# GRU weights in six transfers, warm-up from one constant, and a rearranged last stage

**Profile.** How to read it: one execution, slowest core, us unless ns; L and a number is a source line. 1 busy time by engine, 2 the same in 40 slices (tenths; PEclk the granted TensorE clock), 3 DMA queues, 4 the chain that set the end, 5 groups by cost and what they waited for, 6 DMA issues and landing times.

```text
span 491.5 us, 33340 instructions
## 1 busy us (share of the span) xinstructions
PE 473.2 (96%) x14670; PEld 367.6 (75%) x14670; DVE 384.2 (78%) x1709; ACT 207.6 (42%) x1004; POOL 99.8 (20%) x521
## 2 busy tenths in 40 slices
PE   7899999999999999999999999999999999999897
PEld 6566767777777777777777877777677777877676
DVE  2666668777888789887888779888898778887775
ACT  2233334444444434444444444454444444444341
POOL 1221222222222222222222222222222222222100
PEclk9999999999999999999999999999999999999999
DMA  4122220000000000000000000000000000000000
GB/s 150 57 69 71 77 80 4 5 5 15 17 4 6 15 26 4 5 4 16 26 5 5 4 26 15 5 4 15 26 4 7 4 16 15 5 4 16 15 0 23
DMA packets 8259, 10.68 MB, mean 22 GB/s; under 512 B 1329, under 2 KB 6705, under 8 KB 8114
## 3 DMA queue, kind: packets, MB, share of 16 engines
q1 hardware_dynamic: 8114, 8.55, 5.6%
HBM read 7.50 MB, written 1.05 MB: 17 GB/s over the span
## 4 chain that ended last, share of the span: by engine, by line
PE 85%; DVE 12%; issue 2%; ACT 0%; POOL 0%; POOLq 0%; DVEq 0%
PE ps_r L745 19%; PE ps_z L745 11%; PE ps_hn L740 10%; PE ps_gu L815 8%; PE ps_moe L838 7%; PE ps_gu L811 7%; PE ps_r L723 6%; PE ps_gu L895 5%; PE ps_gi L769 3%; DVE ps_hn L523 2%; DVE ps_hn L508 2%; DVE ps_r L505 2%; DVE ps_r L518 2%; PE ps_z L723 2%; DVE hid L534 2%
## 5 line engine op out<-in xcount | busy, mean ns | idle before, releaser
L415 ACT ACTIVATE cand_mul<-ps_r 128x8 f32<-128x8 f32 x256 | 47.1, 184 | 194.9 <-DVE ps_r L505 194.0
L376 POOL TENSOR_TENSOR hist<-hid,ones 128x8 f32<-128x8 f32 x256 | 53.0, 207 | 362.7 <-DVE hid L534 362.7
L505 DVE STREAM_TRANSPOSE ps_r<-ps_r 128x64 f32<-128x64 f32 x256 | 67.5, 264 | 72.8 <-PE ps_r L745 70.9
L745 PE MATMUL ps_r<-w_hh,hid 128*8 128x64 f32 x4096 | 106.4, 221 | 10.3 <-DVE hid L534 9.6
L745 PE MATMUL ps_z<-w_hh,hid 128*32 128x64 f32 x4096 | 110.4, 224 | 0.7 <-issue 0.6
L740 PE MATMUL ps_hn<-w_hh,hid 128*4 128x64 f32 x4096 | 104.5, 219 | 0.9 <-issue 0.5
L745 PEld LDWEIGHTS ps_r<-w_hh,hid 128*8 128x8 f32 x4096 | 61.0, 94 | 49.8 <-DVE hid L534 36.1
L745 PEld LDWEIGHTS ps_z<-w_hh,hid 128*32 128x32 f32 x4096 | 88.4, 142 | 0.9 <-issue 0.8
L740 PEld LDWEIGHTS ps_hn<-w_hh,hid 128*4 128x4 f32 x4096 | 69.0, 87 | 2.2 <-issue 0.7
L508 DVE STREAM_TRANSPOSE ps_hn<-ps_hn 128x64 f32<-128x64 f32 x256 | 67.9, 265 | 1.5 <-PE ps_hn L740 1.1
L523 DVE STREAM_TRANSPOSE ps_hn<-ps_z 128x64 f32<-128x64 f32 x256 | 67.9, 265 | 1.1 <-ACT ps_z L418 1.1
(11 more groups left out here) (117 smaller groups left out, 433.7 us busy)
## 6 DMA issues: line engine op xcount, KB each, us to landing
gate_up<-in_gu SPq DMA_DIRECT2D x8, 256.0 KB, 2.7
x_pre<-in_x_c SPq DMA_DIRECT2D x8, 128.0 KB, 2.0
down<-in_dn SPq DMA_DIRECT2D x8, 128.0 KB, 2.3
x_res<-in_x_c SPq DMA_DIRECT2D x8, 128.0 KB, 2.1
out_c<-out_sb SPq DMA_DIRECT2D x8, 128.0 KB, 1.9
w_hh<-in_w_hh SPq DMA_DIRECT2D x1, 768.0 KB, 5.6
w_ih<-in_w_ih SPq DMA_DIRECT2D x1, 512.0 KB, 4.1
w_ih<-in_w_ih SPq DMA_DIRECT2D x1, 256.0 KB, 4.1
```

The lines of the kernel that those rows point to most:

```text
L505: nc.vector.transpose(turned_r[:, :], ps_r[:, 0:BLOCK]).then_inc(r_turned, 1)
L745: last = nc.tensor.matmul(gate_round(ps, quad, steps), hid_in_round(s, k, steps), gate_cols(w_hh, k, gate, quad), start=False, stop=True, ...
```

**Timings so far.**

| what | before |
|---|---|
| median of 3 runs | 493.69 us |
| the profiled execution's own time | 493.27 us |
| its span | 491.5 us |
| TensorE (PE) busy | 473.2 us, 96% |
| VectorE (DVE) busy | 384.2 us, 78% |
| ScalarE (ACT) busy | 207.6 us, 42% |
| granted TensorE clock | 1.0 of full speed |
| chain that ended last | PE 85%, DVE 12%, issue 2% |

**Reference program.**

```python
def cell(h, x):                       # 256 steps in sequence, L0 condition
    gi = x @ W_ih + b_ih
    gh = h @ W_hh + b_hh
    r = sigmoid(i_r + h_r); z = sigmoid(i_z + h_z)
    n = tanh(i_n + r * h_n)
    return (1.0 - z) * n + z * h

# L0: shared expert + 8 experts, top 2 by sigmoid
x = x + L0_ffn(L0_cond(cond_2048, x))
# L1: depthwise causal convolution of 4 taps, then 8 experts of width 16, softmax, top 2
x = x + L1_ffn(L1_cond(x, cond_2048[:, None, :], b))
```

**Patch.**

1. The load of `w_ih` goes from two transfers to three (r, z, n) and that of `w_hh` from one to three (r, n, z), each with its own semaphore; the input products of chunk 0 wait by gate, as do the products of the first GRU step.
2. GpSimd makes `ones` first, and the warm-up products read only `ones`, so they wait for one constant and not for all five.
3. Chunk 6's last transpose and its two `up1` products move from the stage before the last to the start of the last stage. For this chunk 7 gets its own `x1_last`, and its projection goes to the bank `ps_gi`. Chunk 6's sum into `out_sb` follows chunk 7's convolution.
4. The warm-up products in the last stage go from 6 and 7 to 4 and 5.
5. Chunk 7's result is computed by halves from two banks and stored in two transfers.

```diff
-            sp.dma_start(w_ih[:, :, 0:2 * D], w_ih_d[:, :, 0:2 * D]).then_inc(loaded_in_rz, 16)
-            sp.dma_start(w_ih[:, :, 2 * D:G3], w_ih_d[:, :, 2 * D:G3]).then_inc(loaded_in_n, 16)
-            sp.dma_start(w_hh[:, :, :], w_hh_d).then_inc(loaded_gru, 16)
+            for gate, loaded in ((0, loaded_in_r), (1, loaded_in_z), (2, loaded_in_n)):
+                cols = slice(D * gate, D * (gate + 1))
+                sp.dma_start(w_ih[:, :, cols], w_ih_d[:, :, cols]).then_inc(loaded, 16)
+            for gate, loaded in ((0, loaded_r), (2, loaded_n), (1, loaded_z)):
+                cols = slice(D * gate, D * (gate + 1))
+                sp.dma_start(w_hh[:, :, cols], w_hh_d[:, :, cols]).then_inc(loaded, 16)
...
+                if moe1 and c - 2 == CHUNKS - 1:
+                    for half in range(HALVES):
+                        sp.wait_ge(out_ready, c - 1 + half)
+                        sp.dma_start(out_c[c - 2][:, half * P:(half + 1) * P], out_sb[:, half, :]).then_inc(stored, 16)
...
+            nc.gpsimd.memset(ones[:, :, :], 1.0).then_inc(pool_const, 1)
             nc.gpsimd.memset(ident[:, :], 0.0).then_inc(pool_const, 1)
             nc.gpsimd.memset(before[:, :, :], 1.0).then_inc(pool_const, 1)
-            nc.gpsimd.memset(ones[:, :, :], 1.0).then_inc(pool_const, 1)
...
+                        if step == 0 and q == CHUNKS - 1:
+                            copy_gated(CHUNKS - 2)
+                        if step == 19 and not ends_late(q):
+                            copy_gated(q)
...
+            def result(q):
+                if q == CHUNKS - 1:
+                    dve.wait_ge(stored, 16 * q)
+                    for half in range(HALVES):
+                        dve.wait_ge(moe1_summed, q + 1 + half)
+                        nc.vector.tensor_tensor(out_sb[:, half, :], (ps_moe1, ps_t)[half][:, 0:P],
+                                                x1_last[:, half, CARRY:CARRY + P], ALU.add).then_inc(out_ready, 1)
...
+                if s == 0 and q == CHUNKS - 1:
+                    turn_gated(CHUNKS - 2)
+                    for half in range(HALVES):
+                        up(CHUNKS - 2, half)
+                if s == 19 and not ends_late(q):
+                    turn_gated(q)
+                if s in (20, 22) and not ends_late(q):
+                    up(q, (20, 22).index(s))
...
+            def up(q, half):
+                if half == 0:
+                    pe.wait_ge(gated1_c_ready, q + 1)
+                split = q == CHUNKS - 1
+                into = ps_t[:, 0:P] if split and half == 1 else ps_moe1[:, half * P:(half + 1) * P]
+                last = nc.tensor.matmul(into, up1[:, half * P:(half + 1) * P], gated1_c[:, :],
+                                        start=(half == 0 or split), stop=True, skip_group_check=True)
+                if split or half == HALVES - 1:
+                    last.then_inc(moe1_summed, 1)
...
-            LONE_WARM_UPS = {7: 6, 18: 7}
+            LONE_WARM_UPS = {7: 4, 18: 5}
...
+            pe.wait_ge(pool_const, 1)
+            for _ in range(WARM_UPS):
+                nc.tensor.matmul(ps_gu[:, 0:D], ones[:, 0, :], ones[:, :, :], start=True, stop=True)
             pe.wait_ge(pool_const, POOL_CONSTS)
-            for _ in range(WARM_UPS):
-                keep_warm()
             pe.wait_ge(biases_ready, BIASES)
             pe.wait_ge(cleared, CLEARS)
             for col in range(COLS):
                 bias_part(ps_gi, col)
-            pe.wait_ge(loaded_in_rz, 16)
-            for j in range(PRE_PARTS):
-                pre_rz(0, j)
+            for loaded, parts in ((loaded_in_r, (0, 4, 1, 5)), (loaded_in_z, (2, 6, 3, 7))):
+                pe.wait_ge(loaded, 16)
+                for j in parts:
+                    pre_rz(0, j)
             pe.wait_ge(loaded_in_n, 16)
```

More of the change, by code:

```diff
@@ L103, in build @@
         hidden0_c = [sb(f"hidden0_c_{i}", [P, P]) for i in range(2)]
+        x1_last = sb("x1_last", [P, HALVES, CARRY + P])
         y = sb("y", [P, HALVES, P])
@@ L133, in build @@
         ps_moe1 = bank("ps_moe1", [P, 512])
-        loaded_gru = sem("loaded_gru")
-        loaded_in_rz = sem("loaded_in_rz")
+        loaded_r = sem("loaded_r")
+        loaded_n = sem("loaded_n")
+        loaded_z = sem("loaded_z")
+        loaded_in_r = sem("loaded_in_r")
+        loaded_in_z = sem("loaded_in_z")
         loaded_in_n = sem("loaded_in_n")
@@ L293, in moe1_step, with ends_late, proj_bank, x1_of @@
             return s - 6 if moe0 and not gru else s
+        def ends_late(q):
+            return q == CHUNKS - 2
+        def proj_bank(q):
+            return ps_gi if q == CHUNKS - 1 else ps_moe1
+        def x1_of(q):
+            return x1_last if q == CHUNKS - 1 else x1
         def turned_bank(u, gru):
@@ L344, in run @@
                       .then_inc(x_res_loaded, 16)
-                if moe1:
+                if moe1 and c - 2 == CHUNKS - 1:
+                    for half in range(HALVES):
+                        sp.wait_ge(out_ready, c - 1 + half)
+                        sp.dma_start(out_c[c - 2][:, half * P:(half + 1) * P], out_sb[:, half, :]).then_inc(stored, 16)
+                elif moe1:
                     sp.wait_ge(out_ready, c - 1)
@@ L350, in _ @@
             iterations(run)
-            sp.wait_ge(stored, 16 * CHUNKS)
+            sp.wait_ge(stored, 16 * (CHUNKS + 1))
         @block.gpsimd
         def _(pool):
+            nc.gpsimd.memset(ones[:, :, :], 1.0).then_inc(pool_const, 1)
             nc.gpsimd.memset(ident[:, :], 0.0).then_inc(pool_const, 1)
             nc.gpsimd.memset(before[:, :, :], 1.0).then_inc(pool_const, 1)
-            nc.gpsimd.memset(ones[:, :, :], 1.0).then_inc(pool_const, 1)
             pool.wait_ge(pool_const, 3)
@@ L410, in _, with copy_gated @@
             place_round(0, 0)
+            def copy_gated(q):
+                act.wait_ge(gated1_turned, q + 1)
+                nc.scalar.activation(gated1_c[:, :], ps_moe1[:, D:D + P], ACT.Copy).then_inc(gated1_c_ready, 1)
             def gru_step(c, s):
@@ L464, in run @@
                             act.wait_ge(top1_ready, 2 * (q + 1))
-                            nc.scalar.activation(sig_up[:, :], ps_moe1[:, E1 * I1:E1 * I1 + E1], ACT.Sigmoid,
+                            nc.scalar.activation(sig_up[:, :], proj_bank(q)[:, E1 * I1:E1 * I1 + E1], ACT.Sigmoid,
                                                  bias=neg_top1[:, 0:1]).then_inc(exp_ready, 1)
-                            nc.scalar.activation(sig_dn[:, :], ps_moe1[:, E1 * I1:E1 * I1 + E1], ACT.Sigmoid,
+                            nc.scalar.activation(sig_dn[:, :], proj_bank(q)[:, E1 * I1:E1 * I1 + E1], ACT.Sigmoid,
                                                  bias=top1[:, 0:1], scale=-1.0).then_inc(exp_ready, 1)
-                            nc.scalar.activation(sig_hx[:, :], ps_moe1[:, 0:E1 * I1], ACT.Sigmoid)\
+                            nc.scalar.activation(sig_hx[:, :], proj_bank(q)[:, 0:E1 * I1], ACT.Sigmoid)\
                               .then_inc(sig_hx_ready, 1)
[L472 to L475, removed]
+                        if step == 0 and q == CHUNKS - 1:
+                            copy_gated(CHUNKS - 2)
+                        if step == 19 and not ends_late(q):
+                            copy_gated(q)
                     if pre and s == IN_PLACE_AT:
@@ L602, in moe0_part @@
                         dve.wait_ge(carried, q)
-                    nc.vector.tensor_tensor(x1[:, :, CARRY:CARRY + P],
+                    nc.vector.tensor_tensor(x1_of(q)[:, :, CARRY:CARRY + P],
                                             ps_moe0[:, 0:D].rearrange("p (c t) -> p c t", c=HALVES), x_res[:, :, :],
@@ L608, in conv @@
                 for half in range(HALVES):
-                    src = x1[:, half, B * tap:B * tap + P]
+                    src = x1_of(q)[:, half, B * tap:B * tap + P]
                     w = cond[:, half, tap:tap + 1]
@@ L624, in moe1_part @@
                     dve.wait_ge(x1_ready, q + 1)
+                    if ends_late(q):
+                        nc.vector.tensor_copy(x1_last[:, :, 0:CARRY], x1[:, :, P:P + CARRY]).then_inc(carried, 1)
                 if s in (0, 1, 6, 7):
@@ L628, in moe1_part @@
                     dve.wait_ge(proj1_summed, q + 1)
-                    nc.vector.tensor_reduce(top1[:, :], ps_moe1[:, E1 * I1:E1 * I1 + E1], AX.X, ALU.max)\
+                    nc.vector.tensor_reduce(top1[:, :], proj_bank(q)[:, E1 * I1:E1 * I1 + E1], AX.X, ALU.max)\
                       .then_inc(top1_ready, 1)
-                    nc.vector.tensor_copy(logits1[:, :], ps_moe1[:, E1 * I1:E1 * I1 + E1]).then_inc(logits1_ready, 1)
+                    nc.vector.tensor_copy(logits1[:, :], proj_bank(q)[:, E1 * I1:E1 * I1 + E1]).then_inc(logits1_ready, 1)
                     dve.wait_ge(top1_ready, 2 * q + 1)
@@ L658, in moe1_part @@
                     dve.wait_ge(sig_hx_ready, q + 1)
```

(28 more changed lines are left out.)

**Predicted.** TensorE, 96% busy, was taken to set the pace nearly throughout. From 493.69 us, 1.0 for the head and 0.7 for the tail were subtracted, giving 492.0 us, range 491.4 to 493.0.

**After the run.** New time over old: 0.9969, so close to no change.

The changed kernel takes 491.94 us (median of 20 runs, 490.75 to 494.73). The kernel before takes 493.77 us in the 20 runs beside it (491.52 to 496.17). The ratio is 0.9969 with a 95% interval of 0.9955 to 0.9983, so the change saves 0.3%, about 1.5 us by the ratio (0.8 to 2.2) and 1.8 us by the medians.

The account below looks back on a forecast made before the run.

Parts of the forecast that it names:

- The queue ahead of the first step has no gap: Head: warm-up starts at about 1.15 instead of 2.15, TensorE's following products move up too; gain 1.0 us.
- The weights are there in time: Head: first uses of w_ih at 6.3 and w_hh at 9.4 us still follow their landings at 6.1 and 8.9.
- The tail gives 0.7: End of kernel: earlier last transpose, fewer warm-ups and the last result by halves together save 0.7 us.
- the last unit's transpose: Tail: without chunk 6's second products ahead, it starts some 0.25 us earlier; 0.15 is left after last-stage delay.
- the second row of warm-ups: Last stage: four passes of 0.22 us less let the transpose wait for VectorE alone; gain 0.5 us.
- The halves of the last result: Chunk 7's result: gain 0.1 us at most, as the second store queues behind the first.
- The rival: Weight loads: slower streaming lands w_hh's last part 2.5 us later, first step stalls: 494.3 us; slower by over 0.2%: 0.04.

Follow-up runs that it names:

- the head alone: Kernel before plus ones made first, warm-up reading ones alone and weights in six transfers, old tail: 492.04 us, ratio 0.9960.
- the tail: Kernel before plus chunk 6's last products in the last stage, 4 and 5 warm-ups, last result by halves, old head: 492.81 us, ratio 0.9976.

**Why the prediction was right.**

The median of 491.94 us lies on the forecast 492.0 us. That it falls so close is luck, as the saving is known only to within 0.7 us (1.5, interval 0.8 to 2.2), and the pieces that the traces show add up to 1.1 us where the forecast had 1.7. The measured outcome has two causes. **The main one is that TensorE's queue ahead of the first GRU step starts 1 us earlier**, since the warm-up products wait for one constant instead of five: with the early warm-up alone the kernel took 492.42 us against 494.00 (ratio 0.9972, 0.9950 to 0.9994), and with the whole head of the change but not its tail 492.04 us (0.9960, 0.9938 to 0.9983). The other is the rearranged last stage with its shorter row of warm-ups, 0.5 us by the traces, in each of four kernels with it against four without. That leaves 1.0 us of the 1.5 for the head.

- **"The queue ahead of the first step has no gap, so all of it moves up by 1.0 us."** The start moved from 2.15 to 1.16, and the times allow the size: 1.4 us for the warm-up alone, interval 0.3 to 2.5, which holds 1.0 and 0.5 alike. But the traces show no plain shift. The queue begins at TensorE's lower clock, 1.2 GHz, and the rise to 2.4 GHz came between 4.9 and 10.6 us in the eight profiled executions. The first state follows it with a slope of about a half: with one and the same head, a rise at 5.6 instead of 6.6 us brought it from 12.51 to 12.03. With the rise at nearly the same moment (6.5 and 6.6), the earlier start gave 0.6 us (12.51 to 11.91), since the work done in the added microsecond is done at half rate. So the term of 1.0 us holds only if the rise moves up as well, and eight executions are too few to show that it does. The two latest rises, 10.0 and 10.6 us, are both among the five executions with the early warm-up; whether it makes a late rise likelier is open. In the profile of after the rise at 10.0 made the first state 1.1 us later than before. The Trainium skill, page "TensorE: Matmul & The Clock Gate", section "Part 1: The HAM clock gate", says the number of slow matmuls at a kernel's start varies between runs of the same kernel. The traces agree: in the three with exactly the head of the changed kernel the rise came at 4.9, 5.8 and 10.0 us.
- **"The weights are there in time, and the split brings each first part earlier."** In the traces of before and after they were in time, and the first part of `w_ih` landed at 5.2 us instead of 6.1. What was left out is that the later parts land later: the n part of `w_ih`, third in the queue instead of second, at 7.7 to 8.2 us against 6.8 to 7.5, and the last part of `w_hh` at 10.0 to 10.4 against 9.0 to 10.2 for the whole. Where the clock rose earliest, at 4.9 us, this was felt: the input products of n took 0.14 us longer in the chain, and from the first hn products (those of the n gate with the state) to the first state it was 0.1 us longer. With the added wait of 0.1 us, the start 1 us earlier and the rise 0.7 us earlier than in the trace at 5.6 brought the first state from 12.03 only to 11.49.
- **What the six transfers are worth stays open.** Alone they gave a ratio of 0.9983 (0.9963 to 1.0003). The changed kernel with three transfers gave 0.9975 (0.9958 to 0.9992), with six 0.9969. The early warm-up alone gave 0.9972, with six transfers 0.9960. All three pairs lean to the six (0.8, 0.3 and 0.6 us), and none is clear of noise. The traces show their cost, 0.1 us for the added wait ahead of the first hn products (0.14 us of issue against 0.04), and no wait that they removed: with the early warm-up and three transfers the input products followed the bias products without a gap in one execution, and in the other `w_ih` landed at 6.8 us just as slow bias passes ended. A gain is possible where the rise is early. There, with the early warm-up, the input products began at 6.0 and 6.4 us, and the one transfer for r and z landed between 6.0 and 6.8 in the four executions that had it; no execution with an early rise, an early warm-up and three transfers was profiled.
- **"The tail gives 0.7."** It gave 0.5: from the last state to the end 27.1 us before, 26.6 to 26.7 in all four kernels with the new tail. From the last state to the sum `x1` the gain was 0.2 (16.91 to 16.70; the prediction had 0.25 from the last unit's transpose, less 0.1). From there to `gated` nothing changed (5.57 both), so chunk 6's products and four warm-ups filled TensorE without a delay that reached VectorE. The mis-sized term is the second row of warm-ups, forecast at 0.5: it gave 0.31 (from `gated` to `gated_c` 1.02 to 0.71). The transpose no longer queues, but one that waits for its data took 0.33 us where the queued one added 0.12, and this was left out of the sum. The halves of the last result, forecast at 0.1 at most, gave 0.07 (4.09 us from transpose to end with it whole, 4.02 with halves). But the last sum starts 0.10 us after its products in the new code and 0.03 before, so that from `gated_c` to the end nothing was gained (3.64 us before, 3.66 after). The sum of the parts is 0.2 + 0.3 + 0.0.
- **The rival, that six transfers in 1 KB rows stream slower and stall the first step by 2.5 us**, did not come at that size: the parts of `w_ih` landed 3.2 us after their issue and those of `w_hh` 4.7 (medians). The last part of `w_hh` landed at 10.0 us, 1.1 us later than the whole had in the trace of before and not 2.5, and the first state was held by slow passes.

The sum of 1.7 us fits the ratio's interval of 0.8 to 2.2 us. Its parts by trace are 0.5 for the tail and 0.6 for the early warm-up where the clock rises at one moment. The remaining 0.4 us of 1.5 is within the interval; that an earlier rise or the six transfers bring it is argued, not shown. Timed one by one, the head (2.0 us) and the tail (1.2 us) add up to more than the 1.5 us that they gave together, which shows how wide the intervals are (1.1 us to either side for one experiment).

**What to carry to other kernels.**

What runs first on TensorE should wait for the least it can: here the warm-up needed one constant and had waited for five. When a transfer is cut into parts on one queue, look at the last part as well as the first: here it landed later than before. When a filler product is taken out of a queue, count the product behind it as one that waits, with its full latency, and not as a queued one. A head of a few microseconds at the lower clock is worth judging by many timed runs and by the duration of equal passes, since two profiled executions can show the opposite of the medians.

**What the runs showed of the hardware.**

- The rise from 0.21 to 0.11 us a pass of 128 columns came anywhere from 4.9 to 10.6 us, though TensorE was hardly idle after its first product (gaps of at most 0.23 us). The first state moved with it, over 2.4 us (11.49 to 13.86).
- TensorE stands idle for 0.4 to 0.7 us in the middle of a row of equal products in some executions and not in others at the same step. Between the 14th and the 15th state it did so in four of the eight. Between the fifth and the sixth it did in the profile of before alone:

```profile
20.02 0.39 PE L740 MATMUL ps_hn<-w_hh,hid 128*4 128x64 f32 x12
20.88 0.23 PE L740 MATMUL ps_hn<-w_hh,hid 128*4 128x64 f32 x2 [0.47 <-issue]
```

The sixth state came 2.47 us after the fifth there and 1.75 us in after. From the first to the last state the eight executions took 450.6 to 452.1 us, with the same work in the same order: 451.9 before, 451.4 after, 452.1 with the head alone. With the 2.4 us by which the first state moves, this is as much as the runs of one kernel spread over, 4 to 5 us. The cause of the stalls is not known.
- The runs of a kernel can fall into two groups. With the early warm-up alone seven took 491.6 to 492.5 us and five 494.1 to 494.4, with none between. The gap of 1.6 us is about what a late rise costs in the first state (11.63 to 13.61), but none of the five slower runs was profiled, so this is not shown.
- The landing of the same 768 KB from the same issue time took 5.6 to 6.9 us in four executions.
